# Conditioned transformer layer on one core: a second buffer for the modulated input and deeper output rings in the projection stage

**Profiler page.** How to read it: one execution, slowest core, us unless ns; L and a number is a source line. 1 busy time by engine, 2 the same in 40 slices (tenths; PEclk the granted TensorE clock), 3 DMA queues, 4 the chain that set the end, 5 groups by cost and what they waited for, 6 DMA issues and landing times. The chain is left out here.

```text
span 2456.7 us, 45629 instructions
## 1 busy us (share of the span) xinstructions
PE 2304.2 (94%) x14725; PEld 1679.1 (68%) x14725; DVE 1610.5 (66%) x2869; ACT 1262.4 (51%) x2202; POOL 1170.4 (48%) x705
## 2 busy tenths in 40 slices
PE   6599989879999999999999999779999999999999
PEld 1367667656666666666666666457787787877887
DVE  6456556468889888898988889555444444444443
ACT  2134333368888888888888888532211212112121
POOL 4333332189998998899879988111000010000100
PEclk9699999989999999999999999889999999999999
DMA  6378888899999999999999999242201211011100
GB/s 231 107 263 304 285 286 285 304 405 356 329 331 372 331 331 330 371 328 332 340 344 351 336 340 328 68 132 74 78 26 64 67 40 56 30 64 61 46 34 18
DMA packets 242873, 539.06 MB, mean 219 GB/s; under 512 B 29805, under 2 KB 83053, under 8 KB 242810
## 3 DMA queue, kind: packets, MB, share of 16 engines
q1 hardware_dynamic: 232312, 525.35, 60.2%
q10 hardware_dynamic: 10498, 12.94, 1.6%
HBM read 420.73 MB, written 117.47 MB: 219 GB/s over the span
## 5 line engine op out<-in xcount | busy, mean ns | idle before, releaser
L987 POOL TENSOR_TENSOR b_bias<-b_bias,b_mask 128x1024 f32<-128x1024 f32 x448 | 946.1, 2151 | 149.3 <-DMA b_mask<-mask_scratch 76.3
L1084 ACT ACTIVATE b_prob<-b_bias,b_negmax 128x1024 f32<-128x1024 f32 x512 | 588.4, 1149 | 99.2 <-DVE b_negmax L1146 96.0
L1146 DVE CUSTOM_DVE_ANT_0 b_bias<-b_p_s,b_bias 128x1024 f32<-128x1024 f32 x512 | 619.9, 1211 | 28.3 <-POOL b_bias L987 16.8
L1155 DVE COPY b_probt<-b_p_tb 128x512 f32<-128x512 f32 x512 | 352.6, 689 | 100.6 <-PE b_p_tb L1023 100.6
L1494 ACT ACTIVATE f_act_f<-f_p_h,f_b 128x512 f32<-128x512 f32 x128 | 87.2, 686 | 579.9 <-PE f_p_h L1407 579.9
L1005 PE MATMUL b_p_s<-b_key,b_q 128*128 128x512 f32 x1024 | 366.4, 439 | 19.8 <-DMA b_q<-q_scratch 14.5
L1355 POOL TENSOR_TENSOR f_yb<-f_y,f_b 128x512 f32<-128x512 f32 x32 | 41.2, 1287 | 714.4 <-DVE f_y L1522 705.8
L1023 PEld LDWEIGHTS b_p_ta<-k_ident,b_prob 128*128 128x128 f32 x2048 | 235.8, 141 | 132.2 <-issue 81.1
L1023 PE MATMUL b_p_ta<-k_ident,b_prob 128*128 128x128 f32 x2048 | 315.4, 277 | 8.8 <-ACT b_probt L1093 3.6
L1023 PE MATMUL b_p_tb<-k_ident,b_prob 128*128 128x128 f32 x2048 | 322.4, 280 | 0.0
L1093 ACT ACTIVATE b_probt<-b_p_ta 128x512 f32<-128x512 f32 x512 | 298.9, 584 | 18.2 <-PE b_p_ta L1023 9.1
(11 more groups left out here) (199 smaller groups left out, 2830.0 us busy)
## 6 DMA issues: line engine op xcount, KB each, us to landing
b_bias<-in_fside_Bx16xSxS SPq DMA_DIRECT2D x512, 512.0 KB, 5.4
b_key<-k_scratch SPq DMA_DIRECT2D x64, 512.0 KB, 5.8
b_q<-q_scratch SPq DMA_DIRECT2D x64, 512.0 KB, 6.7
q_scratch<-a_out_hi SPq DMA_DIRECT2D x64, 256.0 KB, 2.4
q_scratch<-a_out_lo SPq DMA_DIRECT2D x64, 256.0 KB, 2.4
k_scratch<-a_out_hi SPq DMA_DIRECT2D x64, 256.0 KB, 3.9
k_scratch<-a_out_lo SPq DMA_DIRECT2D x64, 256.0 KB, 3.4
c_xin<-in_x SPq DMA_DIRECT2D x4, 2048.0 KB, 13.1
```

The source lines that it names most:

```text
L987: pool.tensor_tensor(bias[:, buf, :], bias[:, buf, :], mask[:, r, :], ALU.add).then_inc(masked, 1)
L1084: act.activation(prob[:, j % NPROB, :], bias[:, j % NBIAS, :], ACT.Exp, bias=negmax[:, h % 2, col:col + 1], scale=-1.0, accum_out=total[:, ...
L1146: dve.tensor_tensor_reduce(bias[:, j % NBIAS, :], p_s[j % 2][:, :], bias[:, j % NBIAS, :], -1.0, NO_KEY, ALU.add, ALU.min, negmax[:, h % 2 ...
L1155: dve.tensor_copy(probt[:, h % 2, r // 2, NKC // 2:NKC, t * P:(t + 1) * P], p_tb[j % 2][:, :].rearrange("p (c n) -> p c n", n=P)).then_inc ...
```

**Old kernel.**

| what | before |
|---|---|
| runs | 2461.97, 2456.68, 2463.46 us |
| the profiled execution | 2458.5 us, span of the profile 2456.7 us |
| mean granted TensorE clock | 0.974 of full speed |
| first and last start of a projection matmul, queries | 114.3 us, 460.1 us |
| last group of projection matmuls, values, starts last at | 482.5 us |
| busy share of the span: TensorE, VectorE, ScalarE, GpSimd | 94%, 66%, 51%, 48% |

**Reference program.**

```python
x = hidden_states + strength * response          # response = x @ basis @ basis.T[:, :R] @ resp_w.T + biases
emb = silu(sin_emb(timestep)) @ W_ada + b_ada
scale, shift = split(emb[:, None, :], 2)
x = ln(x) * (1.0 + scale) + shift
q = (x @ Wq + bq); k = (x @ Wk + bk); v = (x @ Wv + bv)     # 16 heads of 32
scores = q / sqrt(32) @ k.T + attention_bias, masked
ctx = softmax(scores) @ v
x = x + (ctx @ Wo + bo)
return x + gelu2((ln(x) * g2 + beta2) @ W1 + b1) @ W2 + b2
```

**Patch.** Queries and keys get rings of 8 instead of 4 for their high and low parts, and their float32 form keeps 2 buffers instead of 4. Values get 4 buffers instead of 2. `xm_hi` and `xm_lo` become two buffers each, chosen by the parity of the block; so `high` and `low` for block n wait for the outputs of block n-2 rather than n-1, and `low` is done before the eviction of output 11 instead of after it. The load of the conditioning vectors goes from SyncE's queue, after the stores of values, to ScalarE's, before `high`. The block loop holds two blocks in its body, since parity must be known.

```diff
-RING = 4
+RING = 8
-        xm_hi = k.sb("xm_hi", [P, KC, TB], F32R)
-        xm_lo = k.sb("xm_lo", [P, KC, TB], F32R)
-        out_f = k.sb("out_f", [P, RING, TB])
+        xm_hi = [k.sb(f"xm_hi{i}", [P, KC, TB], F32R) for i in range(2)]
+        xm_lo = [k.sb(f"xm_lo{i}", [P, KC, TB], F32R) for i in range(2)]
+        out_f = k.sb("out_f", [P, 2, TB])
-        v = k.sb("v", [P, 2, D])
+        v = k.sb("v", [P, NT, D])
...
-            slot(0, False)
-            with eng.Fori(1, NBLK - 1) as m:
-                slot(m, False)
-            slot(NBLK - 1, True)
+            slot(0, 0, False)
+            with eng.Fori(0, NBLK // 2 - 2) as w:
+                slot(2 * w + 1, 1, False)
+                slot(2 * w + 2, 0, False)
+            for m in range(NBLK - 3, NBLK):
+                slot(m, m % 2, m == NBLK - 1)
...
         def _(sp):
-            def load_cond(n, b):
-                at_least(sp, xm_set, NT * n)
-                sp.dma_start(cond[:, :], scratch["cond"][b].partition_broadcast(P)).then_inc(cond_in, 16)
...
-                    sp.dma_start(v_blk[m, t], v[:, t % 2, :].rearrange("p (g c) -> p g c", g=KC)).then_inc(v_out[t % 2], 16)
-                if more:
-                    load_cond(m + 2, (m + 2) // 2)
+                    sp.dma_start(v_blk[m, t], v[:, t, :].rearrange("p (g c) -> p g c", g=KC)).then_inc(v_out[t], 16)
...
         def _(act):
-            def high(n, c):
+            def high(n, par, c):
                 act.wait_ge(xmt_ps, KC * n + c + 1)
-                at_least(act, out_ps, NOUT * n)
-                act.activation(xm_hi[:, c, :], xm_bank[c][:, :], ACT.Copy).then_inc(hi_set, 1)
+                at_least(act, out_ps, NOUT * (n - 1))
+                act.activation(xm_hi[par][:, c, :], xm_bank[c][:, :], ACT.Copy).then_inc(hi_set, 1)
...
+            def load_cond(n, b):
+                act.wait_ge(xm_set, NT * n)
+                act.dma_start(cond[:, :], scratch["cond"][b].partition_broadcast(P)).then_inc(cond_in, 16)
...
+                        at_least(act, qk_lo, NQK * m + i - 1)
                         at_least(act, qk_out[r], 64 * (NQK // RING * m + i // RING))
-                        act.activation(out_f[:, r, :], p_out[i % 3][:, :], ACT.Identity, bias=bias, scale=(scale, 1.0)[side])
+                        act.activation(out_f[:, i % 2, :], p_out[i % 3][:, :], ACT.Identity, bias=bias, scale=(scale, 1.0)[side])
...
                 if not last:
+                    if not (isinstance(m, int) and m == NBLK - 2):
+                        load_cond(m + 2, (m + 2) // 2)
                     for c in range(KC):
-                        high(m + 1, c)
+                        high(m + 1, 1 - par, c)
...
         def _(dve):
-            def low(n, c):
+            def low(n, par, c):
                 dve.wait_ge(hi_set, KC * n + c + 1)
-                dve.tensor_tensor(xm_lo[:, c, :], xm_bank[c][:, :], xm_hi[:, c, :].bitcast(F32), ALU.subtract).then_inc(lo_set, 1)
+                at_least(dve, out_ps, NOUT * (n - 1))
+                dve.tensor_tensor(xm_lo[par][:, c, :], xm_bank[c][:, :], xm_hi[par][:, c, :].bitcast(F32), ALU.subtract).then_inc(lo_set, 1)
...
                 for i in range(NOUT):
+                    if i == NOUT - 1 and not last:
+                        for c in range(KC):
+                            low(m + 1, 1 - par, c)
...
-                        at_least(dve, v_out[t % 2], 16 * (NT // 2 * m + t // 2))
-                        dve.tensor_tensor(v[:, t % 2, :], p_out[i % 3][:, :], bias_v[:, :], ALU.add).then_inc(v_set, 1)
+                        at_least(dve, v_out[t], 16 * m)
+                        dve.tensor_tensor(v[:, t, :], p_out[i % 3][:, :], bias_v[:, :], ALU.add).then_inc(v_set, 1)
...
-                if not last:
-                    for c in range(KC):
-                        low(m + 1, c)
```

More of the change, by code:

```diff
@@ L504, in projections @@
         mask_in, mask_out = k.sems("mask_in", 2), k.sems("mask_out", 2)
-        qk_out, v_out, xo_out = k.sems("qk_out", RING), k.sems("v_out", 2), k.sem("xo_out")
+        qk_out, v_out, xo_out = k.sems("qk_out", RING), k.sems("v_out", NT), k.sem("xo_out")
         xt_ps, xt_set, feat_ps, feat_hi, feat_set, resp_ps = (k.sem(n) for n in ("xt_ps", "xt_set", "feat_ps", "feat_hi", "feat_set", "resp_ps"))
@@ L569, in _ @@
             load(0)
-            load_cond(0, 0)
+            sp.dma_start(cond[:, :], scratch["cond"][0].partition_broadcast(P)).then_inc(cond_in, 16)
             sp.dma_start(bias_v[:, :], io["L1_cond_bv"].partition_broadcast(P)).then_inc(bias_in, 16)
@@ L577, in _ @@
             load(1)
-            load_cond(1, 0)
             store_xo(0)
@@ L586, in _ @@
                 sp.wait_ge(qk_out[i], 64 * NBLK * NQK // RING)
-            for i in range(2):
-                sp.wait_ge(v_out[i], 16 * NBLK * NT // 2)
+            for t in range(NT):
+                sp.wait_ge(v_out[t], 16 * NBLK)
             sp.wait_ge(xo_out, 16 * NBLK)
@@ L600, in front @@
             def front(n):
-                pool.wait_ge(cond_in, 16 * (n + 1))
+                pool.wait_ge(cond_in, 16 * n if not isinstance(n, int) or n else 16)
                 pool.wait_ge(x_in, 16 * (n + 1))
@@ L655, in transpose_xm, with output @@
                 last.then_inc(xmt_ps, 1)
-            def output(m, i):
+            def output(m, par, i):
+                high, low = xm_hi[par], xm_lo[par]
                 bank = i % 3
@@ L670, in output @@
                     cols = slice(j * P, (j + 1) * P)
-                    parts = [((w_hi[:, c, cols], xm_hi[:, c, :]), (w_lo[:, c, cols], xm_hi[:, c, :]), (w_hi[:, c, cols], xm_lo[:, c, :]))
+                    parts = [((w_hi[:, c, cols], high[:, c, :]), (w_lo[:, c, cols], high[:, c, :]), (w_hi[:, c, cols], low[:, c, :]))
                              for c in range(KC)]
@@ L675, in output @@
                     cols = slice((i - NQK) * P, (i - NQK + 1) * P)
-                    parts = [((xm_hi[:, c, cols], w_hi[:, c, :]), (xm_hi[:, c, cols], w_lo[:, c, :]), (xm_lo[:, c, cols], w_hi[:, c, :]))
+                    parts = [((high[:, c, cols], w_hi[:, c, :]), (high[:, c, cols], w_lo[:, c, :]), (low[:, c, cols], w_hi[:, c, :]))
                              for c in range(KC)]
@@ L695, in front, with slot @@
                     transpose_xm(n, c)
-            def slot(m, last):
+            def slot(m, par, last):
                 for i in range(NOUT):
-                    output(m, i)
+                    output(m, par, i)
                     if last:
@@ L744, in front @@
                 for c in range(KC):
-                    high(n, c)
+                    high(n, 0, c)
                 act.wait_ge(bqk_in, 2 * 16 * KC)
@@ L821, in front, with slot @@
                 for c in range(KC):
-                    low(n, c)
+                    low(n, 0, c)
                 dve.wait_ge(bias_in, 32)
-            def slot(m, last):
+            def slot(m, par, last):
                 for i in range(NOUT):
+                    if i == NOUT - 1 and not last:
+                        for c in range(KC):
+                            low(m + 1, 1 - par, c)
                     if i < NQK:
@@ L829, in slot @@
                         r = i % RING
-                        dve.tensor_tensor(out_lo[:, r, :], out_f[:, r, :], out_hi[:, r, :].bitcast(F32), ALU.subtract).then_inc(qk_lo, 1)
+                        dve.tensor_tensor(out_lo[:, r, :], out_f[:, i % 2, :], out_hi[:, r, :].bitcast(F32), ALU.subtract).then_inc(qk_lo, 1)
                     else:
```

**Effect.** Faster: a run takes 1.1% less time than it did.

The changed kernel takes 2434.1 us, the median of four runs (2429.47 to 2434.76), against 2462.54 us of before in the same four comparisons: 28.4 us less, a ratio of 0.9885 with a 95% interval of 0.9866 to 0.9905. The profiled execution has a span of 2427.7 us, 29.0 us less than the one of before.

What follows compares the result with a forecast made beforehand. TensorE was taken to set the pace in the projections. Seven boundaries at about 4.5 us gave 32 us, less 4 us of waits for x left 28 us: 2434 us, between 2423 and 2452 us.

Steps and rivals of the forecast that it cites:

- The boundary shown loses about 4.6 us of waiting: Projections, last output of a block to the next x's transposes: of 10.43 us, 4.6 us waiting for high and low parts goes.
- two outputs back to back: At the boundary shown, TensorE's time for two outputs without a gap was put at about 5.8 us of the 10.43 us.
- The 0.85 us before the transposes of the modulated input may go too: At the boundary shown, this further wait before the transposes of y may vanish, making 4.6 to 5.4 us gained there.
- Seven boundaries at about 4.5 us are 32 us: Projections, all block boundaries: the others are milder than the one shown, about 4.5 us on average, 32 us gained in all.
- the 20.4 us of waiting for low parts: Wait over all boundaries before the change: 2.9 us each over seven, against 3.6 us at the boundary shown.
- 4 us come back as waits for x: Projections: stores and loads squeezed into shorter blocks make loads of x late, costing 4 us in all and leaving 28 us.
- The attention keeps its length: The attention, which follows a barrier after the projections, should take as long as before.
- The rival, transfers that fall behind and a longer program: Projections: x late every block returns the gain; doubled loop body and float32 ring add 1 to 2 us per block: 2473 us; chance 0.04.

**Why the prediction was right.**

The prediction gave 2434 us with a range of 2423 to 2452; measured were 2434.1 us, from 2462.54. The main cause is the one that it named: at a block boundary the low parts of the next block's input (what is left of it after ScalarE's rounding) stood in VectorE's program behind evictions of values, and those waited about 6 us for a store to free one of two buffers. Four buffers of values alone, with nothing else changed, took 20.4 us out of the blocks (334.60 to 314.17 us from the first to the last) and the time to 2441.8 us. The second buffer of modulated input, which lets the high and low parts be made before the last output ends, gave the other 6.5 us (314.17 to 307.70 us). Deeper rings and the move of the conditioning vectors to another queue gave nothing (314.76 against 314.17 us). That the wait cost time only through what stood behind it is shown by the changed kernel with two buffers of values put back: its blocks took 339.94 us, and with nothing else changed than the low parts made one eviction earlier, ahead of the wait, 307.28 us.

Point by point:

- *The boundary shown loses about 4.6 us of waiting.* Right: 10.43 us from the last output's start to the transposes of x became 5.69 us, 4.7 us less. (For two outputs back to back it took 5.8 us, though the two figures that it gave for one, 1.95 and 1.10 us, make 6.1 us for two; the measured 5.69 us bear out the smaller.)
- *The 0.85 us before the transposes of the modulated input may go too.* It stayed, at 0.90 us. There VectorE is still behind with the modulation itself, and the change does not shorten that.
- *Seven boundaries at about 4.5 us are 32 us.* Too much: the blocks gained 26.9 us. The step took the 20.4 us of waiting for low parts as a measure for all seven boundaries and scaled each boundary down by it. But the wait stood at six of them, 3.4 us each. At the seventh, before the last block, no load of x is queued ahead of the stores of values any more, and VectorE waited 1.8 us for a store instead of 5.7 to 6.5 us (that the load of x makes this difference was not tried apart). The 20.4 us in all were themselves about the term for the low parts: four buffers alone took out as much. The wait of TensorE before the first high part, 0.69 to 0.78 us at each of the seven boundaries (5.0 us in all), and the slower start behind it were the other 6.5 us.
- *4 us come back as waits for x.* x was never late: TensorE's one wait for its load is that of the stage's start, 7.7 us before and 8.5 us after. The only wait of TensorE in this stage that grew by more than 1 us is that of the transposes of x for ScalarE's copies of their results, from 4.3 to 7.5 us in all, and it cost nothing: from the first eight transposes to the next eight it was 2.08 to 2.13 us before and 2.01 to 2.19 us after. Before, at four boundaries the transposes themselves had taken longer, at a lower granted clock.
- *The attention keeps its length.* Its first to last matmul took 1079.7 us before and 1080.0 us after.
- *The rival, transfers that fall behind and a longer program:* the transfers kept up, 298 to 321 GB/s in slices 3 to 7 of the profile instead of 263 to 304. A store of values took 7.4 us from issue to landing in the median instead of 3.1 us, but nothing waits for it with four buffers. This goes with the number of buffers, not with the pace: with four buffers alone it was already 6.3 us, and with two buffers at the same pace, the low parts ahead of the wait, 2.7 us. The float32 ring of two did make ScalarE wait for VectorE, 6.4 us in all, but no wait of TensorE goes back to it. With two buffers of values put back into the changed kernel the store did matter: VectorE waited 6.9 to 8.4 us for a store at six boundaries, and the time was 2466.3 us.

So the sum was met partly by luck. The boundaries gave 5 us less than the 32 us forecast, none of the 4 us put down for waits for x came at a boundary, and in the two profiles 2.8 us came from ahead of the first output: there the feature matmuls of the first block took 6.17 us before, most of them at a granted clock of 0.50 of full speed, and 3.70 us after, nearly all at 1.00. The change does not touch them.

The Trainium skill, "Perfetto Trace Analysis", section "Optimization Strategy", says that the same gap repeating on the engine that should be saturated can mean that there is no room for the next tile, by the number of buffers or the size of tiles. This case agrees: 1.2 to 2.1 us of idle TensorE before the first low part and 0.69 us before the first high part, block after block, both gone with more buffers. It also shows that another order can stand in for part of the buffers: with two buffers of values and the second buffer of modulated input, but the low parts made ahead of the eviction that waits, the blocks took 307.28 us against 307.70 us.

**What to carry to other kernels.**

Look at what stands behind each wait of an engine that runs in program order: a wait for a store on an engine that is only 66% busy cost 20 us here because work that TensorE needed stood behind it, and with that work moved ahead of it (and the second buffer that lets it run early) the same engine still waited 34 us for stores and no block got longer. A second buffer for the data helps only if what fills it is free to run early; with the waiting eviction still in front it gave nothing (ratio 1.0015 to the kernel before). When you multiply the wait of one boundary, count how many boundaries have it, since first and last blocks differ in what is queued ahead.

**What was not expected of the hardware.**

The granted clock fell to half (1.2 GHz) at four of the boundaries of before, after the gap for the low parts and while the low parts' matmuls came one in 0.6 us as VectorE delivered them. At two more, with gaps of 1.83 and 1.71 us, it did not fall. The columns here are the stretch, its length, busy times of TensorE, its weight loads, VectorE, ScalarE and GpSimd, the granted clock, the DMA share and GB/s; kernel before:

```profile
308.00:310.00 2.00, 1.42 (x3) 0.76 (x3) 2.00 (x4) 0.00 (x0) 0.00 (x0) 0.73 0.91 259
310.00:312.00 2.00, 2.00 (x8) 1.56 (x8) 0.21 (x1) 0.82 (x2) 0.00 (x0) 0.50 1.19 200
312.00:314.00 2.00, 1.64 (x13) 1.32 (x12) 0.69 (x1) 1.74 (x4) 0.00 (x0) 0.91 0.83 277
```

It cost little, 0.2 to 0.7 us a boundary. The distances from block start to block start, less the idle time before the first low part, were 46.55 to 46.93 us with the fall and 46.26 and 46.35 us without it, since the transposes of x, slower at that clock, then waited less for ScalarE (0.22 to 0.36 us instead of 1.05). In the changed kernel the clock stays at its upper level (2.4 GHz) from block 0 to the end of the stage.

A single profile's span is a coarse measure here. In the kernel with the low parts ahead, the feed-forward stage, which none of these changes touches, took 876.7 us from first to last matmul, and 868.6 us in the changed kernel. A part of it, 1700 to 2000 us, first in the kernel with the low parts ahead, then in the changed one:

```profile
1700.00:2000.00 300.00, 293.36 (x1260) 236.27 (x1259) 128.09 (x219) 52.00 (x79) 24.45 (x36) 0.98 0.17 54
```

```profile
1700.00:2000.00 300.00, 295.51 (x1287) 238.11 (x1286) 130.62 (x222) 52.24 (x80) 24.45 (x36) 1.00 0.17 53
```

At a granted clock of 0.98 instead of 1.00 it got 1260 matmuls through where the other got 1287. The distances between the block starts of the same two kernels agree within 0.16 us, but for one that differs by 0.53 us, and are the better measure of this change.
